# First layer of a four-layer graph network: table copy in shorter rows, type lookups and edge gates placed later, more lead for matrices, sums and their copy

## What was changed

The eight big copies are written as rows of 14 table rows (14 x 52 x 4 = 2912 bytes) in place of 49 (10192 bytes), and the DMA call gets `max_dma_last_dim`, the bound on the bytes of one descriptor's row. In the plan, layer 0's type lookups stand no earlier than 15 us behind the copy's modelled end (85 us) and 10 us apart; the edge gates begin 10 us behind it in place of at 30 us. In layer 0, each group's comparisons, sums and stage copy are placed 6 us earlier against its adds.

```diff
+COPY_ROWS = 14
+LEAD = (6.0, 0.0, 0.0, 0.0)
...
-            ready = parts_end.get(batch_of(g), 1e9) + 9
+            ready = parts_end.get(batch_of(g), 1e9) + 9 + LEAD[layer]
...
-                at = now - 11 - WINDOW * len(stages)
+                at = now - 11 - LEAD[layer] - WINDOW * len(stages)
...
-                put(now - 8, "PE", layer, "group", g, "sums")
-                put(now - 3, "ACT", layer, "group", g, "stage")
+                put(now - 8 - LEAD[layer], "PE", layer, "group", g, "sums")
+                put(now - 3 - LEAD[layer], "ACT", layer, "group", g, "stage")
...
-                        stream(layer, "look", b, start + 3, LOOK_STAGES)
+                        stream(layer, "look", b, max(start + 3, COPIED + 15 + 10 * b), LOOK_STAGES)
...
-                at = 30 + (end - 60) / BLOCKS * j
+                at = COPIED + 10 + (end - COPIED - 40) / BLOCKS * j
...
-                first, n, b = (NODES // 8 * k, NODES // 8, 49) if k < 8 else (NODES, DUMP, 32)
+                first, n, b = (NODES // 8 * k, NODES // 8, COPY_ROWS) if k < 8 else (NODES, DUMP, 32)
                 to, of = (t[first:first + n, :].rearrange("(a b) w -> a (b w)", b=b) for t in (table, nodes))
-                act.dma_start(to, of).then_inc(s_copied, 16)
+                act.dma_start(to, of, max_dma_last_dim=COPY_ROWS * LOW * 4).then_inc(s_copied, 16)
```

## The program it belongs to

```python
# layer 0
msgs = x[src] * edge_weight[:, None]
x = layernorm(x + segment_sum(msgs, dst, 100000))
# layer 1 (only its inputs that layer 0 also prepares)
gate = silu(edge_attr @ W1.T + b1) @ W2.T + b2
ei, ej = emb[atom_z[src]], emb[atom_z[dst]]
gate = gate + sum(ei * (ej @ adaptW.T), -1)
msg = gate * h[dst] * (cw * node_mult[dst])[:, None]
agg = segment_sum(msg, src) / segment_sum(node_mult[dst], src)
# layer 2: segment_sum(w * x[dst], src) @ weight + bias; layer 3: x @ W, degree-normalized, with self loops
```

## Where the time went without the edit

| | before |
|---|---|
| median of 3 runs | 3009.44 us (3007.89 to 3010.11) |
| profiled execution | 3022.95 us, its span 3020.8 us |
| layer 0: start of the first add on GpSimd | 127.10 us |
| layer 0: start of the last add | 746.70 us |
| pulls that GpSimd issued before the first add | 60 of 196 |
| GpSimd busy over the span | 2094.1 us (69%) |
| TensorE matmul busy over the span | 1976.6 us (65%) |
| TensorE busy in 300 to 400 us | 83.43 us |
| DMA share in 14 to 66 us | 1.00 or 1.01 |

### Its profile

The page is one execution under the profiler, slowest core; times in us unless marked ns, Lnnn a source line. Parts: engine busy times, 40 slices in busy tenths (PEclk is TensorE's granted clock), DMA queues, the critical chain, the costliest instruction groups (busy, mean ns, idle before and its releaser), DMA issues. The chain is left out here.

```text
span 3020.8 us, 48086 instructions
## 1 busy us (share of the span) xinstructions
PE 1976.6 (65%) x18048; PEld 1357.2 (45%) x18048; DVE 1534.7 (51%) x3127; ACT 1414.6 (47%) x2732; POOL 2094.1 (69%) x1582
## 2 busy tenths in 40 slices
PE   2778888887355555656677676777657777776700
PEld 1445454444233333333656554555445565555500
DVE  2210101001856666654876675666445555555499
ACT  2434444444344454455455554555524554554443
POOL 6487776776778888776777677665578888887500
PEclk9955555555555555555565676565555665666555
DMA  9545444443656655664797888796744554544399
GB/s 290 142 68 116 97 88 95 96 96 37 207 139 173 163 145 144 170 156 83 98 115 91 103 103 93 91 102 83 66 130 108 119 120 106 119 107 105 70 389 368
DMA packets 384319, 391.98 MB, mean 130 GB/s; under 512 B 266730, under 2 KB 293290, under 8 KB 383578
## 3 DMA queue, kind: packets, MB, share of 16 engines
q1 hardware_dynamic: 86874, 232.94, 23.5%
q0 software_dynamic: 137984, 44.66, 22.5%
q10 hardware_dynamic: 159232, 111.32, 15.3%
HBM read 200.70 MB, written 209.04 MB: 136 GB/s over the span
## 5 line engine op out<-in xcount | busy, mean ns | idle before, releaser
L823 PE MATMUL ps<-key_bits 17*128 17x512 bf16 x784 | 402.2, 566 | 380.4 <-ACT key_bits L641 272.0
L650 ACT ACTIVATE same<-ps,less 128x512 bf16<-128x512 f32 x784 | 513.4, 683 | 246.6 <-PE ps L823 230.9
L560 POOL DMA_INDIRECT table<-to_add,src_to x196 | 324.8, 1657 | 186.9 <-issue 164.5
L784 PE MATMUL ps<-parts,same 128*128 128x49 bf16 (+1 forms) x9408 | 414.4, 215 | 20.7 <-ACT same L650 16.3
L784 PEld LDWEIGHTS ps<-parts,same 128*128 128x128 bf16 x9408 | 403.4, 118 | 45.3 <-issue 28.1
L560 POOL DMA_INDIRECT table<-to_add,dst_to x196 | 316.7, 1616 | 148.4 <-issue 85.2
L560 POOL DMA_INDIRECT sums<-to_add,src_to x196 | 322.9, 1647 | 86.7 <-issue 61.8
L560 POOL DMA_INDIRECT sums<-to_add,dst_to x196 | 323.5, 1650 | 81.5 <-issue 55.8
L823 PEld LDWEIGHTS ps<-key_bits 17*128 17x128 bf16 x784 | 63.0, 100 | 630.1 <-ACT key_bits L641 316.2
L858 PE MATMUL ps<-wide,turned 96*128 96x96 f32 x1176 | 237.5, 376 | 67.4 <-ACT turned L626 56.4
L978 DVE SCALAR_TENSOR_TENSOR aim_tmp<-dst_seen,dst_dump 128x4 f32<-128x4 f32 x49 | 8.0, 164 | 503.2 <-ACT dst_seen L646 503.2
(11 more groups left out here) (163 smaller groups left out, 3515.6 us busy)
## 6 DMA issues: line engine op xcount, KB each, us to landing
table<-begin SPq DMA_DIRECT2D x56, 679.0 KB
bin<-table SPq DMA_DIRECT2D x56, 679.0 KB
table<-nodes ACTq DMA_DIRECT2D x8, 2548.0 KB, 39.4
bin<-table SPq DMA_DIRECT2D x56, 364.0 KB
sums<-zeros SPq DMA_DIRECT2D x56, 343.0 KB
bin<-sums SPq DMA_DIRECT2D x56, 343.0 KB
table<-bout ACTq DMA_DIRECT2D x56, 343.0 KB
sums<-bias_c SPq DMA_DIRECT2D x56, 336.0 KB
```

The costliest lines, as they stand in the source:

```text
L560: pool.indirect_dma_start(out=to, out_offset=bass.IndirectOffsetOnAxis(ap=key[:, t:t + 1], axis=0), in_=to_add[:, gg % STAGED, k * width:( ...
L650: act.activation(same[:, gg % SAME, int(stage[5]), :], filled, ACT.Relu, bias=less_16[:, :]).then_inc(s_emptied, 1)
L784: last = pe.matmul(ps_sum[gg % 2][:, to * width:(to + 1) * width], lhsT=same[:, gg % SAME, of, to * P:(to + 1) * P], rhs=parts[:, g % RING ...
L823: last = pe.matmul(fill(m), lhsT=key_bits[:, gg % 2, j * P:(j + 1) * P], rhs=key_bits[:, gg % 2, :], start=True, stop=True)
```

## Timing with the edit

The edit cost 0.78% of the run time.

The changed kernel took 3031.9 us (median of 5 runs, 3028.83 to 3048.3), the kernel before 3009.44 us (median of 5, 3007.89 to 3022.97). The ratio is 1.0078, with a 95% interval of 1.0055 to 1.0102: slower by about 22 us. Measured again in a later session, the ratio was 1.0036 (1.0016 to 1.0056), about 11 us. Both times it is slower; why the two differ in size was not traced.

A forecast was written before the change was run, and what follows sets the result against it. Layer 0 was taken as bound by the table copy up to the first add at 127.1 us, later by TensorE's chain with ScalarE. 37 - 13 = 24 us, perhaps 2 more from the lead, gave 2983 us, range 2960 to 3007.

The forecast's parts named there:

- the first group is then staged before the copy ends: Layer 0's front: group 0 staged before the table copy ends, first add at 85 to 95 us, worth 32 to 42 us.
- what was said of the packets: Layer 0's table copy: packets of 2912 bytes let the gathers pass, where VectorE had waited up to 23.1 us.
- That the first add then starts when the copy has landed: Layer 0's front: the first add starts once the table copy has landed, estimated at 85 to 95 us.
- The term for what is given back: TensorE in layer 0: three gates (19 us) and six or seven lookups (12 us) now follow; 12 to 15 us lost.
- The sum: Whole kernel: 37 - 13 = 24 us gained, with perhaps 2 us more from the lead; other layers keep their work.
- the prediction's bound in mid-layer: Layer 0 after the front: TensorE's chain with ScalarE, 83% busy, is the bound, not GpSimd.
- the 6 us of lead: Layer 0: the lead changes little where TensorE is the bound, 5 us either way; perhaps 2 us gained in the sum.
- The rival named in the prediction: Layer 0's copy runs slower in small packets, ending at 110 us; whole about 3020 us; slower by over 0.2%: chance 0.10.
- Its other half: Rival's second part: lookups crowded every 10 us behind the copy make TensorE lose all of the rest; whole about 3020 us.

## Looking back

### Why the prediction was wrong

- **The main cause of the loss: issuing the copy in small rows blocks ScalarE.** The prediction took the table copy in rows of 2912 bytes to cost the engine that issues it nothing more. ScalarE's nine copy DMAs took 61.18 us to issue in place of 6.14 us, and ScalarE's first own instruction moved from 16.7 to 71.9 us. TensorE waited for it for 62.1 us and VectorE for 54.8 us, no row buffer came free, and GpSimd stood still for 31.9 us. With the old copy put back alone, the kernel was level with the kernel before (ratio 0.9992, layer 0's last add at 746.1 us, 746.7 before). With the small rows kept but issued by SyncE, it was faster, at 0.9932. With the small rows given to the kernel before alone, issued by ScalarE, it was slower, at 1.0029.
- **The failed step: "the first group is then staged before the copy ends", with the first add at 85 to 95 us, worth 32 to 42 us.** The copy ended at 90.9 us, but the first group was staged only at 108.3 us, and GpSimd's list reached the add at 117.2 us, worth 9.9 us in place of 32 to 42. With the copy issued from SyncE's queue the first add started at 85.2 us. So what was said of the packets held: with large ones the longest wait for gathered rows was 23.1 us in the kernel before and 28.1 us in the changed kernel with the old copy, with small ones on SyncE's queue 8.8 us. That the first add then starts when the copy has landed did not hold: GpSimd's 60 pulls ahead of it, the last of them 1.25 us apart and without a wait, set the 85.2 us. The Trainium skill, in "DMA: Bandwidth & Descriptors", section "Queues, rings and completion order", says that a DMA engine takes turns between queues packet by packet; the longest waits of 28.1 and 8.8 us under packets of 33 and 2.9 KB agree with it. In the section "Issuing engines are not separate DMA queues" it calls the time that the issuing engine's sequencer takes to start a DMA usually small against the DMA itself; that does not hold here, where with 2912-byte rows issuing took 61.18 of the 80.2 us from the copy's first issue to its end.
- **The term for what is given back was too small.** The prediction counted three gates (19 us) and six or seven lookups (12 us) of TensorE's as moved behind the first add, but took only 12 to 15 us as lost, the rest hidden in waits or done ahead. The sizes were right: 18.5 and 12.0 us more in the stretch from first to last add. TensorE's busy time in the stretch grew by only 18.3 us (507.4 to 525.7): the sums of two groups, 3.7 us, were done ahead of the first add, and the remaining 8 us are spread over its other instructions. But nothing was hidden in waits. TensorE's busy share stayed the same (507.4 of 620 us before, 0.82; 525.7 of 646 after, 0.81), so 18.3 us of work cost 18.3 / 0.82 = 22 us of the 25.9 us by which the stretch grew; the other 4 us were not traced. In the four kernels with the new places of lookups and gates (the changed kernel, measured twice, with the old copy, with the copy on SyncE, and with lead 0) the stretch was 643.8 to 647.0 us, in the three with the old places 619.6 to 622.7 us.
- **The sum.** Forecast: 37 us won, 13 lost, and some 2 won by the lead. Measured in layer 0: 9.9 won, 25.9 lost, so its last add started 16.0 us later. The median grew by 22.5 us in the first measurement and by 10.9 us in the repeated one (2998.61 - 2987.67), where the last add started 13.8 us later than in the trace of the kernel before. The differences of some us between layer 0 and the whole lie in the other layers and weren't traced to a cause: the same kernel took 768.2 and 740.3 us for layer 2 in its two traces.
- **What was right.** The stretch follows TensorE's work, as the prediction's bound in mid-layer has it (GpSimd was busy for 454 of 646 us there), and the 6 us of lead are nearly worthless: without them the stretch was 643.8 us, with them 645.5. The rival named in the prediction, a slow copy of small packets that ends at 110 us, did not happen: it ended at 90.9 us in the changed kernel, 80.8 before, and at 83.5 us with the small rows given to the kernel before alone. Its other half, that TensorE loses more behind the copy than was counted on, did (25.9 us in place of 12 to 15). The blocked ScalarE stands in neither the forecast nor the rival.

### What to carry to other kernels

When a DMA is cut into smaller rows, look at the issuing engine as well as at the DMA engines: its issue time may grow (here from 6.1 to 61.2 us, of the 80 us that the copy lasted), and then the DMA belongs on an engine whose list has nothing urgent behind it. When work is moved out of the way of a start, ask what the engine will do in the time that comes free. With the copy on SyncE's queue, the moved lookups and gates made the first add 14.2 us earlier (85.2 against 99.4) and the stretch behind it 26.6 us longer, and the whole time was the same (ratios 0.9932 and 0.9933). Compare the first and last event of a stage in each variant; those two numbers took this change apart where the total times alone would not. But trace a kernel more than once before a difference in a later stage is put down to a change.

### What the runs showed that was not expected

- Nine DMAs of 20.9 MB in 2912-byte rows took 61.2 us to issue from ScalarE and 61.6 us from SyncE, against 6.1 us in large packets. In all six traces with small rows it was 53.9 to 61.6 us. The nine took 0.6 to 13.3 us each:

```profile
L582 ACTq DMA_DIRECT2D table<-nodes x9: 619/8239/13262, 10.7 to 67.2; - x9
```

  The first two took 0.62 and 0.66 us, as in the kernel before (median 0.619 us), the third 4.25 us, and the others 4.7 to 13.3 us. So issuing is slow only once the first copies are under way. What then holds the issuing engine is not shown; no run varied the number of packets alone.
- The granted clock of TensorE in the kernel before fell from 1.00 (2.4 GHz) in 100 to 120 us to 0.87 in 120 to 140 and 0.54 in 140 to 180 us, near the 1.2 GHz level, and was 0.52 in 300 to 400 us, though the engine had been busy for 16.3 us of 100 to 120 us and 17.9 us of 120 to 140 us. The chain with ScalarE did not slow down in the trace. TensorE's timeline of the kernel before, the bits of a group and its first `seen` product, at 1.00 and at 0.50:

```profile
94.99 0.60 PE L804 MATMUL ps<-ident_b,bits 128*17 128x128 bf16 x4
...
101.70 0.16 PE L818 MATMUL ps<-ones_b,strict 128*128 128x1 bf16 x1 [0.87 <-ACT strict L643]
...
425.00 0.60 PE L804 MATMUL ps<-ident_b,bits 128*17 128x128 bf16 x4
...
431.72 0.16 PE L818 MATMUL ps<-ones_b,strict 128*128 128x1 bf16 x1 [0.87 <-ACT strict L643]
```

  It is 6.71 and 6.72 us. The profiler models when a matmul ends, but these two are differences of starts, and ScalarE released the second start of each. What the lower clock costs where matmuls run back to back was not measured.
